# Attention sum kept on VectorE in four short instructions, and TensorE's values step moved in between single score steps

## The chip, the cores and the metric

One Trainium2 chip, one core. The time is that of one execution on the device in microseconds (us), the median of the runs shown.

## The reference, cut to what matters

Two graph layers run on x of shape (8, 2048, 256). The change touches only the first, an attention with 4 heads of 64 columns in which the softmax is taken over chunks of 256 nodes, and the results of the 8 chunks are added:

```python
q, k, v = (x @ W.T + b) per head                       # 4 heads of 64
kc, vc = k and v in 8 chunks of 256 nodes
scores = einsum('bhnd,bhjcd->bhnjc', q, kc) / 8
scores = clip(scores, -10, 10); scores = where(mask == 0, -10, scores)
attn = softmax(scores, axis=-1)                        # over the 256 of a chunk
ctx = einsum('bhnjc,bhjcd->bhnd', attn, vc)            # sums over the 8 chunks j
out = layernorm(ctx @ Wo.T + bo + x)
```

The input x of this layer is itself a layernorm with relu, and the layer's result is added to x. The second layer (a graph attention with leaky relu) follows when the first has ended, in its own block, and no line of it is changed.

## The kernel before, in words

Layer 0 runs over 8 batches; each batch is 4 strips (NS = 4) of 512 rows, and each strip is 32 steps (STEPS = 32): step i is chunk c = i // 4 with head h = i % 4. There are 32 strips in all, 1024 steps. Five instruction streams run beside each other, each in the order in which it is written, and pass work on by semaphores:

- TensorE `scores(s, i)` (L652, L653): 4 matmuls of 128x512 into one of 3 PSUM slots (`slot`). Each value of q and k is held as a high and a low part.
- ScalarE (L802): exp over the slot, 128x1024, in place.
- VectorE `clip(s, i)` (L938): the clip and mask of 128x1024 from the slot to `probs` (4 buffers), which frees the slot.
- TensorE `values(s, i)` (L665): 32 matmuls of 128x66 into `outs` (2 buffers in PSUM). One column is the softmax's denominator.
- VectorE `invert` (L944): the reciprocal of the denominators, into `inv`, and `scale` (L952, L958): `outs` times `inv`. For the first chunk (c == 0) the product goes straight to `ctx_sum`, for the other 28 steps of a strip to `parts` (4 buffers).
- GpSimd `add_part` (L494): adds `parts` to `ctx_sum`, 28 times a strip, in between the seven instructions of `finish` (L486), which normalise the strip before.

VectorE's loop has iterations 0 to 34 in a strip: iteration i does `invert(i - 3)`, `scale(i - 3)`, then `clip(i)`, then side work: the copy of the turned sum (`copy_turned`, L902) in iteration 1, `close` (L910) in iteration 3, its statistics (L920, L925) in iteration 6, layernorm work for the next batch in iterations 18 to 25 (L847, L855, L859), relu (L864) in 26 and 29, and the queries of the next strip (`queries`, L894) in 30 and 31.

TensorE's order before: two score steps, then two values steps (`values` of i - 3 and i - 2 after each odd i), so the values come in runs of 64 matmuls. At the start of a strip come `turn` (L613, transposes of the sum of the strip before) ahead of step 2 and `project` (L625) ahead of step 4; at its end the queries of the next strip (L602), after steps 30 and 31, and then `values` of 28 to 31. The high and low parts of q reach their second place by DMAs (`copy_queries`, L379) that wait for VectorE's `queries`, and `scores` of steps 0 and 2 wait for them. In the last strip of a batch the keys (L583, L874), values (L594, L882) and queries of the next batch come instead.

`values(s, i)` waits for `clip(s, i)` and, because `outs` has two buffers, for `scale(s, i - 2)`. `scores` waits for the `clip` that frees its slot, three uses before.

Of the kernel before, what the change touches and what calls it, by code (L numbers as in the profile page):

```python
# [18 lines left out]
ALU = mybir.AluOpType  # L19
# [9 lines left out]
P = 128  # L29
B, N, F = 8, 2048, 256  # L30
H, D = 4, 64
# [7 lines left out]
NS = N // STRIP  # L39
IT = STRIP // P  # L40
# [36 lines left out]
PROBS = 4  # L77
LAG = 2
OUTS = 2
PARTS = 4  # L80
STRIP_ADDS = STEPS - H
TURN_AT = 2
W_AT = 4
BACK = LAG + 1
# [92 lines left out]
def layer0_block(nc, x, adj, wq_t, bq, wk_t, bk, wv_t, bv, wo_t, bo, gamma, beta, w, a, x1, mask_dram, s_dram, d_dram, both):  # L177
    with ExitStack() as ctx:
# [47 lines left out]
        probs = sb("probs", [P, PROBS, JC, STRIP])  # L226
        inv = sb("inv", [P, 2, IT])
        ctx_sum = sb("ctx_sum", [P, IT, H, D])
        parts = sb("parts", [P, PARTS, IT, D])
        ctx_t = sb("ctx_t", [P, KC, STRIP])  # L230
        y = sb("y", [P, IT, F])
        y_stats = sb("y_stats", [P, IT, 6])
# [33 lines left out]
        probs_used = sem("probs_used")  # L266
        inv_done = sem("inv_done")
        ctx_scaled = sem("ctx_scaled")
        ctx_added = sem("ctx_added")
        y_stats_done = sem("y_stats_done")  # L270
        y_moments_done = sem("y_moments_done")
        y_chain = sem("y_chain")
# [20 lines left out]
        def used(b, kind, *name):  # L293

            place = USES[kind][name]
            skipped = 2
            if kind == FIRST:
                skipped = sum(place >= USES[kind][(gone, 0)] for gone in ("turn", "project"))
            return b * BATCH_USES + PROLOGUE_USES - skipped + place

        def spot(kind, *name):

            return slots[used(0, kind, *name) % SLOTS]
# [122 lines left out]
        def _(pool):  # L426
# [58 lines left out]
                        pool.wait_ge(y_chain, g * Y_CHAIN + k)  # L485
                    nc.gpsimd.tensor_tensor(dst, a, c, op).then_inc(y_chain, 1)  # L486

            def add_part(b, s, i):

                g = b * NS + s  # L490
                pool.wait_ge(ctx_scaled, OUTS + g * STEPS + i + 1)
                if i >= 2 * H:
                    pool.wait_ge(ctx_added, g * STRIP_ADDS + i - 2 * H + 1)
                nc.gpsimd.tensor_tensor(ctx_sum[:, :, i % H, :], ctx_sum[:, :, i % H, :], parts[:, i % PARTS, :, :],  # L494
                                        ALU.add).then_inc(ctx_added, 1)

            def batch(b, kind):
                first, last = kind == FIRST, kind == LAST
                for s in range(NS):
                    has_before = s > 0 or not first  # L500
                    before = (b, s - 1) if s > 0 else (b - 1, NS - 1)
                    if has_before:
                        finish(*before, 0, 3)
                    for i in range(H, STEPS):
                        add_part(b, s, i)
                        if has_before and i - H + 3 < Y_CHAIN:
                            finish(*before, i - H + 3, i - H + 4)
                        if s == 0 and not first and i in (21, 24):
                            pair = (i - 21) // 3
                            pool.wait_ge(norm_res_done, 2 * (b - 1) + pair + 1)  # L510
                            residual(b * T_USES + T_USES - 1 + pair, hs[:, (NS - 1) * IT + 2 * pair:(NS - 1) * IT + 2 * pair + 2, :])
                        if s == NS - 1 and last and i == H + Y_CHAIN - 2:
                            pool.wait_ge(y_chain, (b * NS + s) * Y_CHAIN)
                            nc.gpsimd.memset(q_near[:, :, :, D], 1.0)
                            nc.gpsimd.memset(q_far[:, :, :, D], 1.0)
                        if s == NS - 1 and last and i in (STATS1_AT[0][-1] + 1, STATS1_AT[1][-1] + 1):
                            half = i > STATS1_AT[1][-1]
                            inverse_std((B - 1) * NS + 2 + half, slice(half * NT // 2, (half + 1) * NT // 2))
                        if s == 0 and not last and i == 23:
                            inverse_std(b * NS + 2, tiles(NS - 1))  # L520
                        if s > 0 and not last:
                            if i == 17:
                                inverse_std(b * NS + s + 2, tiles(s - 1))
                            if i + BACK - 1 in T_AT:
                                pair = T_AT.index(i + BACK - 1)
                                pool.wait_ge(slot_filled, used(b, kind, "t", s - 1, pair) + 1)
                                residual((b + 1) * T_USES + 2 * (s - 1) + pair + 1,
                                         hs[:, (s - 1) * IT + 2 * pair:(s - 1) * IT + 2 * pair + 2, :])
# [18 lines left out]
        def _(pe):  # L547
# [58 lines left out]

            def turn(g, use, slot):

                pe.wait_ge(ctx_added, (g + 1) * STRIP_ADDS)
                fill(use)  # L610
                for c in range(KC):
                    for q in range(IT):
                        last = nc.tensor.transpose(slot[:, c, q * P:(q + 1) * P],  # L613
                                                   ctx_sum[:, q, 2 * c:2 * c + 2, :].rearrange("p h d -> p (h d)"),
                                                   ident[:, :])
                last.then_inc(slot_filled, 1)
# [23 lines left out]
            def batch(b, kind):  # L640
# [29 lines left out]

                for s in range(NS):
                    has_before = s > 0 or not first
                    for i in range(STEPS):
                        if i == TURN_AT and has_before:
                            turn(b * NS + s - 1, used(b, kind, "turn", s), spot(kind, "turn", s))
                        if i == W_AT and has_before:
                            project(used(b, kind, "turn", s), used(b, kind, "project", s), spot(kind, "project", s))
                        scores(s, i)
                        if i in t_pairs(s) and not last:
                            strip, pair = t_pairs(s)[i]  # L680
                            order = strip + 1 if strip < NS - 1 else 0
                            src = ahead if strip == NS - 1 else hs[:, tiles(strip), :]
                            transposes(src[:, 2 * pair:2 * pair + 2, :], T_USES * (b + 1) + 2 * order + pair + 1,
                                       used(b, kind, "t", strip, pair), spot(kind, "t", strip, pair))
                        if i in Q_AT and s < NS - 1:
                            qu = Q_AT.index(i)
                            queries(s + 1, qu, used(b, kind, "q", s + 1, qu), spot(kind, "q", s + 1, qu))
                        if i in T1_AT and s == NS - 1 and last:
                            pair = T1_AT.index(i)
                            transposes(ahead[:, pair % 2 * 2:pair % 2 * 2 + 2, :], T_USES * B + pair + 1,  # L690
                                       used(b, kind, "t1", pair), spot(kind, "t1", pair))
                        if i in P1_AT and s == NS - 1 and last:
                            pair = P1_AT.index(i)
                            project1(used(b, kind, "t1", pair), used(b, kind, "p1", pair), spot(kind, "p1", pair))
                        if i % 2 == 1 and i >= 2 * LAG - 1:
                            values(s, i - 2 * LAG + 1)
                            values(s, i - 2 * LAG + 2)
                    for i in range(STEPS - LAG, STEPS):
                        if s == NS - 1 and not last:
                            qu = i - (STEPS - LAG)  # L700
                            keys(0, qu, used(b, kind, "t", 0, 1), used(b, kind, "k", 0, qu), spot(kind, "k", 0, qu))
                        values(s, i)
                if not last:
                    for s, hp in k_order()[H // 2:]:
                        keys(s, hp, used(b, kind, "t", s, 1), used(b, kind, "k", s, hp), spot(kind, "k", s, hp))
# [134 lines left out]
        def _(dve):  # L840
# [87 lines left out]
            def batch(b, kind):  # L928
# [17 lines left out]
                def scale(s, i):  # L946

                    g = b * NS + s
                    c, h = divmod(i, H)
                    dve.wait_ge(inv_done, g * STEPS + i + 1)  # L950
                    if c == 0:
                        nc.vector.tensor_tensor(ctx_sum[:, :, h, :], outs[i % OUTS][:, :, 0:D],  # L952
                                                inv[:, i % 2, :].unsqueeze(2).to_broadcast([P, IT, D]),
                                                ALU.mult).then_inc(ctx_scaled, 1)
                        return
                    if s > 0 or kind != FIRST or i >= H + PARTS:
                        dve.wait_ge(ctx_added, g * STRIP_ADDS + i - H - PARTS + 1)
                    nc.vector.tensor_tensor(parts[:, i % PARTS, :, :], outs[i % OUTS][:, :, 0:D],  # L958
                                            inv[:, i % 2, :].unsqueeze(2).to_broadcast([P, IT, D]),
                                            ALU.mult).then_inc(ctx_scaled, 1)  # L960

                def next_strip(s, i):

# [934 lines left out]
```

## Time and profile before

| | |
|---|---|
| median of 3 runs | 4348.82 us (4343.52 to 4352.05) |
| profiled execution's own time | 4348.82 us |
| span of the profiled execution | 4347.0 us |
| mean granted TensorE clock | 0.989 of full speed |
| layer 0 ends, layer 1 begins | about 2870 us |
| busy: TensorE, VectorE, ScalarE, GpSimd | 4092.1, 3646.0, 2945.7, 1355.4 us |

The shares are of the whole span. What the change touches lies in the first 2870 us, where a strip repeats 32 times, so it is best read in stretches of one strip.

### The profile page before, as it was taken

The numbers are of one execution on the slowest core, as the hardware profiler recorded it, in microseconds if no ns is written. First come the engines' busy times: TensorE is split into PE (matmuls) and PEld (weight loads), VectorE is DVE, ScalarE is ACT, GpSimd is POOL, SyncE is SP. The second block draws the span as 40 slices with busy tenths as digits, with TensorE's granted clock in tenths as the row PEclk, the third lists the DMA queues.
The fourth block names the chain that finished last, engine by engine and source line by source line (L and its number), as shares of the span: only waits on it lengthen the run. The fifth ranks groups of instructions, "written<-read, shape, count | busy, mean of one in ns | idle before, by whom it ended". The sixth has DMA issues, their size and how long they took to land. (4 is left out here: it accounts for less than half of the span.)

```text
span 4347.0 us, 168533 instructions
## 1 busy us (share of the span) xinstructions
PE 4092.1 (94%) x72733; PEld 3499.6 (81%) x72733; DVE 3646.0 (84%) x7040; ACT 2945.7 (68%) x3317; POOL 1355.4 (31%) x1509
## 2 busy tenths in 40 slices
PE   6999999999999999999999999869999999999998
PEld 4777777777777777777777777759999999999998
DVE  5787888788778787788788878769999999999998
ACT  5555555555555555555555555459999999999997
POOL 4344354344345354354345434310101000010000
PEclk9999999999999999999999999989999999999999
DMA  5100110101011001011001010141212212122121
GB/s 126 55 26 21 36 32 22 36 22 32 27 31 31 27 22 31 22 36 31 22 27 31 21 31 25 36 112 38 85 30 81 78 38 83 29 85 74 36 73 37
DMA packets 174051, 188.97 MB, mean 43 GB/s; under 512 B 7520, under 2 KB 157408, under 8 KB 173152
## 3 DMA queue, kind: packets, MB, share of 16 engines
q1 hardware_dynamic: 166192, 159.49, 13.1%
q0 software_dynamic: 7088, 18.36, 1.8%
q8 instruction: 587, 9.62, 0.9%
q14 instruction: 184, 1.51, 0.1%
HBM read 110.43 MB, written 38.03 MB: 34 GB/s over the span
## 5 line engine op out<-in xcount | busy, mean ns | idle before, releaser
L802 ACT ACTIVATE slot<-slot,shift 128x1024 f32<-128x1024 f32 x1024 | 1080.0, 1085 | 1064.7 <-PE slot L653 1063.1
L938 DVE SCALAR_TENSOR_TENSOR probs<-slot,bound 128x1024 f32<-128x1024 f32 x1024 | 1244.6, 1218 | 183.7 <-ACT slot L802 179.4
L665 PEld LDWEIGHTS outs<-v_s,probs 128*64 128x64 f32 x32768 | 1012.5, 137 | 281.6 <-issue 157.5
L665 PE MATMUL outs<-v_s,probs 128*64 128x66 f32 x32768 | 1093.9, 224 | 83.1 <-DVE parts L958 80.5
L1572 ACT ACTIVATE u<-s_all,d_sign 128x1024 bf16<-128x1024 f32 x1024 | 1117.5, 1138 | 57.3 <-PE sums L1473 40.9
L652 PE MATMUL slot<-q_hl,k_hl 128*128 128x512 f32 x2048 | 884.1, 432 | 43.8 <-DVE probs L938 36.4
L494 POOL TENSOR_TENSOR ctx_sum<-ctx_sum,parts 128x256 f32<-128x256 f32 x896 | 650.3, 736 | 754.7 <-DVE parts L958 754.3
L653 PE MATMUL slot<-q_hl,k_hl 128*128 128x512 f32 x2048 | 811.0, 396 | 0.0
L1469 PE MATMUL sums<-x_mixed,u 128*128 128x130 f16 x8192 | 785.9, 219 | 4.2 <-issue 4.1
L1473 PE MATMUL sums<-x_mixed,mask 128*128 128x65 f16 x8192 | 759.5, 193 | 6.7 <-issue 6.7
L1704 DVE TENSOR_TENSOR u<-u,mask 128x1024 f16<-128x1024 bf16 x1024 | 689.7, 684 | 78.3 <-ACT u L1572 69.4
L1464 PE MATMUL sums<-x_plain,u 128*128 128x65 f16 x16384 | 608.1, 194 | 56.6 <-DVE u L1713 53.8
L1473 PEld LDWEIGHTS sums<-x_mixed,mask 128*128 128x128 f16 x8192 | 640.7, 98 | 7.7 <-issue 7.7
L1464 PEld LDWEIGHTS sums<-x_plain,u 128*128 128x128 f16 x16384 | 562.1, 98 | 68.3 <-issue 38.7
L1469 PEld LDWEIGHTS sums<-x_mixed,u 128*128 128x128 f16 x8192 | 534.4, 97 | 18.7 <-issue 5.1
L652 PEld LDWEIGHTS slot<-q_hl,k_hl 128*128 128x128 f32 x2048 | 387.2, 189 | 176.9 <-DVE probs L938 68.7
L958 DVE TENSOR_TENSOR parts<-outs,inv 128x256 f32<-128x256 f32 x896 | 380.0, 424 | 100.6 <-POOL ctx_sum L494 10.3
L653 PEld LDWEIGHTS slot<-q_hl,k_hl 128*128 128x128 f32 x2048 | 389.1, 190 | 70.0 <-issue 4.3
L1397 POOL TENSOR_TENSOR mean_neg<-moments,neg_one 128x4 f32<-128x4 f32 x28 | 27.1, 967 | 1113.6 <-DVE moments L1641 1113.6
L1713 DVE TENSOR_TENSOR u<-mask,u 128x1024 f16<-128x1024 f16 x512 | 351.6, 687 | 0.0
L764 ACT ACTIVATE bound<-mask,low 128x1024 f32<-128x1024 uint8 x256 | 293.6, 1147 | 7.7 <-DVE probs L938 6.5
L486 POOL TENSOR_TENSOR y_rstd<-y_moments,eps_s 128x4 f32<-128x4 f32 x32 | 6.5, 202 | 805.6 <-DVE y_moments L925 805.6
(157 smaller groups left out, 3845.3 us busy)
## 6 DMA issues: line engine op xcount, KB each, us to landing
q_hl<-q_hl SPq DMA_DIRECT2D x128, 256.0 KB, 3.7
s_all<-s_turned SPq DMA_DIRECT2D x64, 512.0 KB, 5.6
x_q_s<-in_x SPq DMA_DIRECT2D x32, 512.0 KB, 4.8
x<-y SPq DMA_DIRECT2D x32, 512.0 KB, 3.2
t_o_s<-x SPq DMA_DIRECT2D x16, 1024.0 KB, 5.5
out<-t_o_s SPq DMA_DIRECT2D x16, 1024.0 KB, 6.6
x_q_s<-x SPq DMA_DIRECT2D x28, 512.0 KB, 6.0
probs<-in_adj POOLq DMA_DIRECT2D x12, 512.0 KB, 5.6
```

Source lines behind the costliest of these rows:

```text
L494: nc.gpsimd.tensor_tensor(ctx_sum[:, :, i % H, :], ctx_sum[:, :, i % H, :], parts[:, i % PARTS, :, :], ALU.add).then_inc(ctx_added, 1)
L652: nc.tensor.matmul(slot[:, r, :], kt, q_hl[:, h, 0, :], start=True, stop=False)
L653: end = nc.tensor.matmul(slot[:, r, :], kt, q_hl[:, h, 1, :], start=False, stop=True)
L665: end = nc.tensor.matmul(outs[i % OUTS][rows_of, q, 0:V_COLS], probs[:, i % PROBS, r, q * P + g * D:q * P + (g + 1) * D], v_s[:, c * JC + ...
L802: nc.scalar.activation(slot[:, :, :], slot[:, :, :], ACT.Exp, bias=shift[:, 0:1], scale=SCALE).then_inc(act_done, 1)
L938: nc.vector.scalar_tensor_tensor(probs[:, i % PROBS, :, :], spot(kind, "step", s, i)[:, :, :], P_LOW, bound[:, (i // H) % 2, :, :], ALU.ma ...
L958: nc.vector.tensor_tensor(parts[:, i % PARTS, :, :], outs[i % OUTS][:, :, 0:D], inv[:, i % 2, :].unsqueeze(2).to_broadcast([P, IT, D]), AL ...
L1464: last = nc.tensor.matmul(group[:, side * E1:(side + 1) * E1], left, x_plain[:, h, j // 2, part, :], start=(j == 0 and t % PER_BANK == 0 a ...
L1469: nc.tensor.matmul(group[:, :], u[:, n % RING, cols], x_mixed[:, h, j // 2, 2 * part:2 * part + 2, :].rearrange("p k e -> p (k e)"), start ...
L1473: last = nc.tensor.matmul(group[:, E1:SUM_W], mask16[:, j, i0 + t * P:i0 + (t + 1) * P], x_mixed[:, h, j // 2, 4 + part, :], start=False, ...
L1572: nc.scalar.activation(cond[:, n % RING, :], s_all[:, m % HALVES, :], ACT.Relu, bias=d_sign[:, j, h:h + 1], scale=SIGN_SCALE).then_inc(con ...
L1704: nc.vector.tensor_tensor(u[:, n % RING, :], cond[:, n % RING, :], mask16[:, j, first:first + HALF], ALU.min).then_inc(u_made, 1)
```

## The change

GpSimd's `add_part` with the `parts` buffers and its semaphore goes. For c > 0 VectorE now multiplies by `inv` and adds to `ctx_sum` itself, in one instruction for each of the 4 row tiles, since the scalar operand has one value per partition. On TensorE each values step follows its own score step with a lag of 2 instead of coming in pairs, and step 0 of the next strip is issued ahead of the last values step of a strip.

```diff
-            def add_part(b, s, i):
-
-                g = b * NS + s
-                pool.wait_ge(ctx_scaled, OUTS + g * STEPS + i + 1)
-                if i >= 2 * H:
-                    pool.wait_ge(ctx_added, g * STRIP_ADDS + i - 2 * H + 1)
-                nc.gpsimd.tensor_tensor(ctx_sum[:, :, i % H, :], ctx_sum[:, :, i % H, :], parts[:, i % PARTS, :, :],
-                                        ALU.add).then_inc(ctx_added, 1)
...
             def turn(g, use, slot):
 
-                pe.wait_ge(ctx_added, (g + 1) * STRIP_ADDS)
+                pe.wait_ge(ctx_scaled, OUTS + (g + 1) * STEPS)
...
-                    for i in range(STEPS):
+                    for i in range(STEPS + LAG):
...
-                        scores(s, i)
+                        if i < STEPS and not (i == 0 and s > 0):
+                            scores(s, i)
+                        if i == STEPS + LAG - 1 and s < NS - 1:
+                            scores(s + 1, 0)
...
-                        if i % 2 == 1 and i >= 2 * LAG - 1:
-                            values(s, i - 2 * LAG + 1)
-                            values(s, i - 2 * LAG + 2)
-                    for i in range(STEPS - LAG, STEPS):
-                        if s == NS - 1 and not last:
-                            qu = i - (STEPS - LAG)
-                            keys(0, qu, used(b, kind, "t", 0, 1), used(b, kind, "k", 0, qu), spot(kind, "k", 0, qu))
-                        values(s, i)
+                        if STEPS - 1 <= i < STEPS - 1 + Q_USES:
+                            qu = i - (STEPS - 1)
+                            if s == NS - 1 and not last:
+                                keys(0, qu, used(b, kind, "t", 0, 1), used(b, kind, "k", 0, qu), spot(kind, "k", 0, qu))
+                        if i >= LAG:
+                            values(s, i - LAG)
...
-                    if s > 0 or kind != FIRST or i >= H + PARTS:
-                        dve.wait_ge(ctx_added, g * STRIP_ADDS + i - H - PARTS + 1)
-                    nc.vector.tensor_tensor(parts[:, i % PARTS, :, :], outs[i % OUTS][:, :, 0:D],
-                                            inv[:, i % 2, :].unsqueeze(2).to_broadcast([P, IT, D]),
-                                            ALU.mult).then_inc(ctx_scaled, 1)
+                    dve.wait_ge(ctx_scaled, OUTS + g * STEPS + i - H + 1)
+                    for q in range(IT):
+                        op = nc.vector.scalar_tensor_tensor(ctx_sum[:, q, h, :], outs[i % OUTS][:, q, 0:D],
+                                                            inv[:, i % 2, q:q + 1], ctx_sum[:, q, h, :], ALU.mult, ALU.add)
+                    op.then_inc(ctx_scaled, 1)
```

## Rows read from the trace of the kernel before

**Rows 1.** The page, part 1: busy time of each engine over the span

```profile
PE 4092.1 (94%) x72733; PEld 3499.6 (81%) x72733; DVE 3646.0 (84%) x7040; ACT 2945.7 (68%) x3317; POOL 1355.4 (31%) x1509
```

**Rows 2.** Two strips: length, then busy time of PE, PEld, DVE, ACT, POOL, clock

```profile
1640.80:1719.75 78.95, 74.98 (x1194) 60.39 (x1192) 64.99 (x128) 45.06 (x44) 38.97 (x43) 1.00 0.11 29
1719.75:1822.00 102.25, 100.59 (x1277) 76.24 (x1276) 81.01 (x158) 52.98 (x57) 38.94 (x43) 1.00 0.06 18
```

**Rows 3.** Waits of VectorE in the strip 1640.8 to 1719.75: us, times, longest

```profile
DVE probs L938 <- ACT slot L802: 4.7, 9, 1.7
DVE y L910 <- PE slot L625: 2.9, 1, 2.9
DVE inv L944 <- PE outs L665: 1.4, 2, 0.8
DVE q_hl L894 <- ACT q_hl L773: 1.0, 1, 1.0
DVE parts L958 <- POOL ctx_sum L494: 0.5, 1, 0.5
```

**Rows 4.** Timeline of VectorE inside a strip: start, duration, instruction

```profile
1232.81 0.15 DVE L944 RECIPROCAL inv<-outs 128x4 f32<-128x4 f32 x1
...
1234.56 0.17 DVE L944 RECIPROCAL inv<-outs 128x4 f32<-128x4 f32 x1
1234.86 0.42 DVE L958 TENSOR_TENSOR parts<-outs,inv 128x256 f32<-128x256 f32 x1
1235.20 1.22 DVE L938 SCALAR_TENSOR_TENSOR probs<-slot,bound 128x1024 f32<-128x1024 f32 x1
1236.33 0.17 DVE L944 RECIPROCAL inv<-outs 128x4 f32<-128x4 f32 x1
...
1280.41 0.17 DVE L944 RECIPROCAL inv<-outs 128x4 f32<-128x4 f32 x1
```

**Rows 5.** Timeline of TensorE: two steps at a time, then a single score step

```profile
1730.54 0.50 PE L652 MATMUL slot<-q_hl,k_hl 128*128 128x512 f32 x1
...
1732.60 2.09 PE L665 MATMUL outs<-v_s,probs 128*64 128x66 f32 x64
1734.62 0.50 PE L652 MATMUL slot<-q_hl,k_hl 128*128 128x512 f32 x1
...
1741.55 0.50 PE L652 MATMUL slot<-q_hl,k_hl 128*128 128x512 f32 x1 [0.18 <-DVE probs L938]
...
1742.67 2.09 PE L665 MATMUL outs<-v_s,probs 128*64 128x66 f32 x64
```

**Rows 6.** Timeline of TensorE at a strip's end: the last, single values step

```profile
1713.84 1.15 PE L665 MATMUL outs<-v_s,probs 128*64 128x66 f32 x32 [2.16 <-DVE parts L958]
1714.92 0.50 PE L652 MATMUL slot<-q_hl,k_hl 128*128 128x512 f32 x1
```

**Rows 7.** Groups of VectorE instructions: count, busy us, mean ns of one

```profile
L874 DVE SCALAR_TENSOR_TENSOR k_hl<-slot,bk_s,k_hl 64x512 fp32r<-64x512 f32 x112 | 83.9, 749 | 30.2 <-ACT k_hl L757 29.4
...
L1764 DVE SCALAR_TENSOR_TENSOR t<-t 128x512 f32<-128x512 f32 x64 | 44.0, 688 | 0.0
...
L1141 DVE TENSOR_SCALAR y<-y,y_moments,y_rstd 128x256 f32<-128x256 f32 x4 | 1.4, 407 | 1.4 <-POOL y_rstd L486 1.4
```

**Rows 8.** Timeline of VectorE: instructions back to back, outside the strips' inside

```profile
1799.10 1.51 DVE L874 SCALAR_TENSOR_TENSOR k_hl<-slot,bk_s,k_hl 64x512 fp32r<-64x512 f32 x2 [0.20 <-ACT k_hl L757]
...
2865.60 1.38 DVE L1141 TENSOR_SCALAR y<-y,y_moments,y_rstd 128x256 f32<-128x256 f32 x4 [1.41 <-POOL y_rstd L486]
...
2875.82 0.23 DVE L1660 TENSOR_TENSOR z<-sd,d_top 128x64 f32<-128x64 f32 x1
2875.96 0.22 DVE L1661 TENSOR_TENSOR d_rel<-sd,d_top 128x64 f32<-128x64 f32 x1
```

**Rows 9.** The page, part 5: GpSimd's addition and what feeds it

```profile
L494 POOL TENSOR_TENSOR ctx_sum<-ctx_sum,parts 128x256 f32<-128x256 f32 x896 | 650.3, 736 | 754.7 <-DVE parts L958 754.3
...
L958 DVE TENSOR_TENSOR parts<-outs,inv 128x256 f32<-128x256 f32 x896 | 380.0, 424 | 100.6 <-POOL ctx_sum L494 10.3
```

**Rows 10.** The page, part 6: the copies of the queries, us to landing

```profile
q_hl<-q_hl SPq DMA_DIRECT2D x128, 256.0 KB, 3.7
```

More of the change, by code:

```diff
@@ L79 @@
 OUTS = 2
-PARTS = 4
-STRIP_ADDS = STEPS - H
 TURN_AT = 2
@@ L228, in layer0_block @@
         ctx_sum = sb("ctx_sum", [P, IT, H, D])
-        parts = sb("parts", [P, PARTS, IT, D])
         ctx_t = sb("ctx_t", [P, KC, STRIP])
@@ L268, in layer0_block @@
         ctx_scaled = sem("ctx_scaled")
-        ctx_added = sem("ctx_added")
         y_stats_done = sem("y_stats_done")
@@ L504, in batch @@
                     for i in range(H, STEPS):
-                        add_part(b, s, i)
                         if has_before and i - H + 3 < Y_CHAIN:
```

## The prediction

> **What bounds the kernel now.** I read the page's busy times first: TensorE is busy for 94% of the span, VectorE for 84%, GpSimd for 31% [rows 1]. These are means over two layers, and the change is all in layer 0, so the next view is the table of stretches with one strip in each. A plain strip takes 78.95 us, with TensorE busy for 74.98 and VectorE for 64.99; the strip that ends in the next batch's keys and values takes 102.25 [rows 2]. The list of VectorE's waits in the plain strip then says who is ahead of whom: 10.5 us of waits (4.7 + 2.9 + 1.4 + 1.0 + 0.5), of which only 0.5 are for GpSimd [rows 3]. Last I read the timeline inside the strip. VectorE's step is 1.77 us from one reciprocal to the next: 0.30 to the scaling, 0.34 from there to the clip, 1.13 from the clip on [rows 4]. TensorE's pair of steps is 2.06 us for two score steps and 2.02 for two values steps, 4.08, so 2.04 a step [rows 5]. So TensorE sets the pace, and VectorE has 0.27 us to spare in each step. That margin is what the change spends. GpSimd isn't a bound: its addition sat idle for 754.7 us waiting for VectorE, against 10.3 us the other way round [rows 9].
>
> I split the strip in two. The inside is iterations 7 to 29 of VectorE, 23 steps, from 1232.81 to 1280.41, which is 47.6 us [rows 4]. VectorE's own work in it is 23 x 1.77 = 40.7, and about 4.15 of side work (layernorm statistics and four normalisations in iterations 18 to 25, two relus), together 44.9; the other 2.7 are waits. The boundary, iteration 30 to the close's statistics in iteration 6, is the rest: 78.95 - 47.6 = 31.35.
>
> **The addition on VectorE.** Removed from VectorE for each of 28 steps a strip: one 128x256 multiplication that takes 0.34 us to the next start [rows 4]. Added: four multiply-adds of 128x64 with `inv` as a scalar operand read per partition. The trace has no such instruction, so I bound it. Its duration: the instruction of the same kind on 512 elements with such a scalar (keys, PSUM input) takes 749 ns, the one without it 688, so the scalar and the PSUM input cost about 0.06 [rows 7]. A two-input instruction of 128x64 takes 0.22 [rows 8], with the 0.06 it is 0.28. What counts is start to start:
>
> - Low end: 0.14, the distance of two 128x64 instructions without a scalar operand [rows 8]. The next starts 0.08 before the last ends.
> - High end: 0.28, no overlap at all, as in the keys, where two instructions of 749 ns take 1.51 together [rows 7, 8].
> - Between: four in a row with two such scalars, of 407 ns each, take 1.38 in all, so (1.38 - 0.407) / 3 = 0.324 start to start: again 0.08 of overlap, scalars or not [rows 7, 8]. That gives 0.28 - 0.08 = 0.20.
>
> I take 0.20. The four additions are nearest to the row of four in a row, all on the same partitions; the keys' two instructions read and write different halves of the partitions. Four starts cost 0.80 in the place of 0.34: +0.46 a step, and VectorE's step becomes 1.13 + 0.30 + 0.80 = 2.23 us. The low end gives 1.13 + 0.30 + 0.56 = 1.99, the high end 1.13 + 0.30 + 1.12 = 2.55.
>
> The keys' 1.51 is where the Trainium skill bears on the choice. VectorE: DVE Perf Modes, section "Two Vector instructions with no wait between them", says that an instruction is held until all earlier ones have finished when an input or output starts in another group of 32 partitions than the last one did in that memory. By that rule, to which the keys' row agrees, the four new ones, which all start at partition 0, aren't held and the sum stands at 0.20; if it were the scalar that held them, it would be the high end. The same page's section on the TRN2 errata gives 120 + FD cycles at 0.96 GHz for an input from PSUM, which makes an estimate of 0.19 us for each of the four and 0.77 together; it speaks against cutting one instruction in four.
>
> The new wait, for the sum of the same head four steps back, is long met. It takes the place of the wait for GpSimd, so the number of waits ahead of the scaling, and the 0.30, stay. What is queued behind on VectorE is the clip, and behind that the scores' slot and the values.
>
> **The addition off GpSimd.** 650.3 us of work leave GpSimd [rows 9]. That gives back the 0.5 us a strip that VectorE waited [rows 3], which I have counted as gone, and nothing else on the path: `turn` waited for the last addition with two score steps in front of it on TensorE.
>
> **TensorE's order.** Before, runs of 8 score matmuls and 64 values matmuls: 2.06 + 2.02. After, runs of 4 and 32. The trace has both: a single score step lasts 1.12 to the values' start (1741.55 to 1742.67) [rows 5], a single values step 1.08 to the next score (1713.84 to 1714.92) [rows 6]. So 2.20 a step against 2.04: each change of run costs 0.08 to 0.09, and each of some 15 pairs of a strip now has two more, +0.16 a step, about +4.9 a strip. TensorE would be the bound again at the low end of VectorE's cost; at 2.23 it lies just under it. The lockstep closes at that: `values(i)` may start after scaling i - 2, its 1.08 and the score's 1.12 are 2.20, and the next scaling comes 2.23 later; exp (1.1) has over 1 us to spare.
>
> **Inside of a strip.** 23 x 2.23 + 4.15 = 55.45 against 47.6: **+7.85**. The waits of 2.7 are used up, which is why it is less than 23 x 0.46 = 10.6.
>
> **Boundary.** VectorE has five more scalings of the new kind in it (steps 27 to 31): 31.35 + 5 x 0.46 = 33.65. Waits that go: for ScalarE's queries 1.0 (VectorE is later, ScalarE isn't), about 1.1 of the 1.4 for the values of steps 28 to 31, because step 28 is issued before the queries rather than behind them, and 1.7 for the first exp of the new strip. The last is the hoisted score step: on TensorE it fills the 2.16 us for which the last values step waited for VectorE [rows 6]. It needs the queries' copy, 3.7 us after VectorE's first `queries` [rows 10], and that is about 4 us after the first and before the last values step can start, so it fits, with the copy as the last thing that it waits for. The wait of 2.9 for `project` stays: its order against steps 0 to 4 is the same. So 33.65 - 3.8 = 29.85: **-1.5**. A plain strip becomes 85.3, **+6.35**.
>
> **Sum.** 24 plain strips x 6.35 = 152. The 7 strips that end in keys have no hoisted step, and their last additions lie beside ScalarE's work for the keys: +7.5 each, 52. The very last strip carries layer 1's first projections, and there VectorE often waits for values, which now come sooner; 28 x 0.46 = 12.9 at most and nothing at least, I take 6. Together +210. The profiled execution's own time is 4348.8, the median too, so 4348.8 + 210 = 4559; I say **4560 us** (+4.8%). Layer 1 doesn't change.
>
> **The rivals.**
>
> 1. *The short instructions cost the low end.* VectorE's step is 1.99 and TensorE's 2.20 sets the pace. Inside: 23 x 2.20, two transposes of 0.6 and a little side work beyond the pace, about 52.3, +4.7; boundary about -1.5. +3.2 x 32 = +100: **4450**. For it: the 0.14 row. Against: that row has no scalar operand and no PSUM input.
> 2. *They don't overlap.* VectorE's step is 2.55: inside 23 x 2.55 + 4.15 = 62.8, +15.2, boundary 1.6 more than above, so about 0. +15.2 x 32 = +490: **4835**. For it: the keys' rows. Against: the four in a row.
> 3. *The other side: the boundary's waits go for good.* With spread values and a hoisted step, VectorE would lose all of its about 8 us of waits there (10.5 less the 2.7 inside). The boundary is then 31.35 + 5 x 0.46 - 8 = 25.7, -5.7. It decides only where the inside grows by less than 5.7, so at the low end (+4.7 inside, 24.1 at the boundary, -7.3): -2.6 x 32 = -80, **4265**. Against it: 2.9 of the 8 are for `project`, whose place doesn't move.
> 4. *The change doesn't do what it says.* The pair's rhythm was set by VectorE's lateness, single steps cost nothing and the additions hide in the margin of 0.27: **4349**. Against it: 0.46 is over 0.27, and even the low end adds 0.22.
>
> **How the numbers follow.** Forecast 0.68, its own range 4490 to 4650 (VectorE's start-to-start 0.17 to 0.24). Rival 1: 0.12. Rival 2: 0.12. Rival 3: 0.05. Rival 4: 0.03. The range takes in the first rival and goes half way to the second: 4440 to 4720. A difference of 0.2% is about what a measurement of this kernel can tell from no change: faster 0.05, same 0.03, slower 0.92.
>
> **What the profile after would show.** 3584 additions of 128x64 at about 280 ns, in fours of about 0.88 us, in the place of 896 x 424 ns; a step of 2.2 to 2.25 us between reciprocals; VectorE's busy time up by some 410 us to about 4050, GpSimd's down by 650 to about 705; values in runs of 32 with 1.08, scores in runs of 4 with 1.12; waits of VectorE for exp nearly gone inside the strip, the wait of 2.9 for `project` still there; TensorE waiting for the scaling in most steps. It would be wrong if the four start every 0.14 or 0.28 us, if the wait for the clip or the scaling costs more with four instructions ahead of it, or if TensorE's changes of run are cheaper than the single ones in the trace.

## The result and the profile after

The changed kernel takes **4496.36 us** (median of 4 runs, 4494.7 to 4497.06) against 4349.16 us before: a ratio of **1.0339, 95% interval 1.0322 to 1.0357**, so 147 us slower. 4560 us was forecast, with a range of 4440 to 4720.

The page of the changed kernel, busy time of each engine, then the groups of the values, the clip and the new additions:

```profile
PE 4246.6 (95%) x72733; PEld 3492.7 (78%) x72733; DVE 4024.7 (90%) x9728; ACT 2977.8 (66%) x3317; POOL 714.7 (16%) x613
...
L925 DVE SCALAR_TENSOR_TENSOR probs<-slot,bound 128x1024 f32<-128x1024 f32 x1024 | 1245.6, 1217 | 90.1 <-ACT slot L789 84.7
L651 PE MATMUL outs<-v_s,probs 128*64 128x66 f32 x32768 | 1179.5, 225 | 62.7 <-DVE ctx_sum L945 58.1
...
L945 DVE SCALAR_TENSOR_TENSOR ctx_sum<-outs,inv,ctx_sum 128x64 f32<-128x64 f32 x3584 | 769.6, 278 | 31.7
```

Against [rows 1], VectorE is busy for 379 us more, GpSimd for 641 us less, and TensorE for 155 us more although it runs the same 72733 matmuls. The last is the first sign that the order of the matmuls has a price. The additions take 278 ns each, where the multiplication before took 424 once [rows 9].

A plain strip, in the table of stretches (length, then busy time of PE, PEld, DVE, ACT, POOL, clock), and VectorE's waits in it:

```profile
1272.50:1356.40 83.90, 80.38 (x1195) 60.29 (x1196) 76.84 (x212) 46.16 (x44) 19.28 (x15) 1.00 0.10 27
```

```profile
DVE y L897 <- PE slot L611: 2.5, 1, 2.5
DVE probs L925 <- ACT slot L789: 1.4, 4, 0.5
DVE q_hl L881 <- ACT q_hl L760: 1.0, 2, 0.8
DVE inv L931 <- PE outs L651: 0.6, 1, 0.6
```

The strip is 5.0 us longer than the one of [rows 2]. Of the 10.5 us of waits in [rows 3], 5.5 are left: those for exp are down from 4.7 to 1.4, the one for GpSimd is gone, the one for `project` has stayed and so has the one for the queries. TensorE is busy for 80.4 of 83.9, 5.4 more than before: it is VectorE and TensorE that both got more to do.

Inside the strip, the timeline of VectorE (start, duration, instruction). The first and last rows are the ends of iterations 7 to 29, as in [rows 4]:

```profile
1288.86 0.15 DVE L931 RECIPROCAL inv<-outs 128x4 f32<-128x4 f32 x1
...
1301.51 0.17 DVE L931 RECIPROCAL inv<-outs 128x4 f32<-128x4 f32 x1
1301.71 0.86 DVE L945 SCALAR_TENSOR_TENSOR ctx_sum<-outs,inv,ctx_sum 128x64 f32<-128x64 f32 x4
1302.49 1.21 DVE L925 SCALAR_TENSOR_TENSOR probs<-slot,bound 128x1024 f32<-128x1024 f32 x1
1303.62 0.17 DVE L931 RECIPROCAL inv<-outs 128x4 f32<-128x4 f32 x1
...
1341.76 0.17 DVE L931 RECIPROCAL inv<-outs 128x4 f32<-128x4 f32 x1
```

The reader is to see three distances. Four additions take 0.78 to the clip, (0.86 - 0.278) / 3 = 0.194 start to start, for a forecast of 0.20. The step is 2.11, not 2.23, because the reciprocal is now followed after 0.20 us, not after the 0.30 of [rows 4]. And the inside takes 52.9 us, for 47.6 before and 55.45 forecast.

The same stretch on TensorE:

```profile
1302.10 0.50 PE L638 MATMUL slot<-q_hl,k_hl 128*128 128x512 f32 x1
...
1303.23 1.15 PE L651 MATMUL outs<-v_s,probs 128*64 128x66 f32 x32
1304.32 0.50 PE L638 MATMUL slot<-q_hl,k_hl 128*128 128x512 f32 x1
```

A score step of 1.13 and a values step of 1.09, 2.22 together, beside 2.04 a step in [rows 5]. Bare, this is longer than VectorE's 2.11. But VectorE's side work comes on top of its steps: 52.9 / 23 = 2.30 us a step over the whole inside. Which of the two sets the pace is read from the busy times of the inside (stretches as above, first the kernel before, then the changed one) and from TensorE's waits in the changed one:

```profile
1232.81:1280.41 47.60, 46.62 (x802) 38.14 (x801) 42.45 (x86) 28.74 (x28) 32.52 (x35) 1.00 0.08 25
```

```profile
1288.86:1341.76 52.90, 50.86 (x803) 38.41 (x802) 51.94 (x156) 30.12 (x28) 19.28 (x15) 1.00 0.07 22
```

```profile
PE outs L651 <- DVE ctx_sum L945: 1.4, 4, 0.7
PE slot L588 <- DVE probs L925: 0.4, 1, 0.4
```

VectorE is busy for 51.94 of the 52.90, and its own list of waits for this stretch is empty. So VectorE sets the pace of the whole inside, with TensorE close behind it.

The starts of `copy_turned` in one batch of the loop give the strips' lengths, plain ones first, the one with the keys last: 78.8, 78.9, 78.9 and 108.5 us before (1483.1 to 1828.2), 83.8, 83.9, 84.1 and 112.4 after (1552.9 to 1917.1). So +5.0 for a plain strip, +3.9 for the one with the keys, +19.1 for this batch. The last strip of layer 0 went from 102.5 to 105.9 us.

### The profile page after: what moved, and what is told of

It is laid out like the page before. It is cut to its first block and busy times, and to the rows that moved or that the text cites. A ratio compares the mean times of both kernels' runs of the same rounds, so it can differ in the third digit from the quotient of the medians.

```text
span 4491.0 us, 168889 instructions
## 1 busy us (share of the span) xinstructions
PE 4246.6 (95%) x72733; PEld 3492.7 (78%) x72733; DVE 4024.7 (90%) x9728; ACT 2977.8 (66%) x3317; POOL 714.7 (16%) x613
## 5 line engine op out<-in xcount | busy, mean ns | idle before, releaser
L789 ACT ACTIVATE slot<-slot,shift 128x1024 f32<-128x1024 f32 x1024 | 1113.5, 1088 | 1184.5 <-PE slot L639 1176.2
L651 PEld LDWEIGHTS outs<-v_s,probs 128*64 128x64 f32 x32768 | 1042.2, 137 | 450.5 <-issue 271.3
L651 PE MATMUL outs<-v_s,probs 128*64 128x66 f32 x32768 | 1179.5, 225 | 62.7 <-DVE ctx_sum L945 58.1
L638 PE MATMUL slot<-q_hl,k_hl 128*128 128x512 f32 x2048 | 919.7, 449 | 59.1 <-DMA q_hl<-q_hl 35.9
L639 PE MATMUL slot<-q_hl,k_hl 128*128 128x512 f32 x2048 | 812.6, 397 | 0.0
L945 DVE SCALAR_TENSOR_TENSOR ctx_sum<-outs,inv,ctx_sum 128x64 f32<-128x64 f32 x3584 | 769.6, 278 | 31.7
L931 DVE RECIPROCAL inv<-outs 128x4 f32<-128x4 f32 x1024 | 175.6, 171 | 28.7 <-PE outs L651 26.9
```

The lines of the kernel that those rows point to most:

```text
L638: nc.tensor.matmul(slot[:, r, :], kt, q_hl[:, h, 0, :], start=True, stop=False)
L639: end = nc.tensor.matmul(slot[:, r, :], kt, q_hl[:, h, 1, :], start=False, stop=True)
L651: end = nc.tensor.matmul(outs[i % OUTS][rows_of, q, 0:V_COLS], probs[:, i % PROBS, r, q * P + g * D:q * P + (g + 1) * D], v_s[:, c * JC + ...
L789: nc.scalar.activation(slot[:, :, :], slot[:, :, :], ACT.Exp, bias=shift[:, 0:1], scale=SCALE).then_inc(act_done, 1)
L945: op = nc.vector.scalar_tensor_tensor(ctx_sum[:, q, h, :], outs[i % OUTS][:, q, 0:D], inv[:, i % 2, q:q + 1], ctx_sum[:, q, h, :], ALU.mul ...
```

## The experiments

Eleven kernels ran. "Batch" below is the mean length of the six batches of the loop in the trace, from the starts of `copy_turned`: 345.5 us before and 364.7 with the whole change. Single batches of one trace differ by 2 to 4 us. Each gain or loss is against the kernel before as it ran beside that experiment, 4349.4 to 4352.5 us.

### The order alone, the additions alone

**order_only**: the kernel before with the change's loop on TensorE, and nothing else of it.

```diff
-                    for i in range(STEPS):
+                    for i in range(STEPS + LAG):
...
+                        if i == STEPS + LAG - 1 and s < NS - 1:
+                            scores(s + 1, 0)
...
-                        if i % 2 == 1 and i >= 2 * LAG - 1:
-                            values(s, i - 2 * LAG + 1)
-                            values(s, i - 2 * LAG + 2)
+                        if i >= LAG:
+                            values(s, i - LAG)
```

> The kernel before with the change's whole TensorE order (single score and values steps, step 0 of the next strip ahead of the last values step) while GpSimd still adds. Theory A, the slower of two engines sets each stretch: TensorE's single steps last 2.21 us where the pairs last 2.04, and VectorE's 1.77 hides under them with its side work; inside of a strip 23 x 2.21 + 1.2 for two transposes = 52.0 against 47.6, boundary 1 to 2 us shorter, about +3 a strip, 4445 us. Rival B, VectorE's additions carry the whole cost: the order alone costs nothing and gives the boundary's 1.5 us a strip, 4300 to 4349 us.

Measured: 4431.87 us, 1.0177 (1.016 to 1.0194), batch 356.2. Theory A, 13 us under its 4445: the mean inside of a plain strip is 50.5 us, not 52.0. GpSimd still adds, VectorE has time to spare, and yet the kernel is 79 us slower: here it is the reciprocals that follow TensorE, 2.21 to 2.22 us apart, as the timeline of VectorE in order_only shows.

```profile
1278.43 0.17 DVE L945 RECIPROCAL inv<-outs 128x4 f32<-128x4 f32 x1
...
1280.64 0.17 DVE L945 RECIPROCAL inv<-outs 128x4 f32<-128x4 f32 x1
...
1282.86 0.17 DVE L945 RECIPROCAL inv<-outs 128x4 f32<-128x4 f32 x1
```

**adds_only**: the kernel before with the additions on VectorE, and TensorE's order as it was.

```diff
-                    nc.vector.tensor_tensor(parts[:, i % PARTS, :, :], outs[i % OUTS][:, :, 0:D],
...
+                    for q in range(IT):
+                        op = nc.vector.scalar_tensor_tensor(ctx_sum[:, q, h, :], outs[i % OUTS][:, q, 0:D],
+                                                            inv[:, i % 2, q:q + 1], ctx_sum[:, q, h, :], ALU.mult, ALU.add)
```

> The kernel before with VectorE's four additions in the place of GpSimd's, and TensorE's order as it was, in pairs. Theory A: VectorE's step is 2.11 and longer than TensorE's 2.04; inside 23 x 2.11 + 4.15 = 52.7, +5.1; the boundary's five new scalings at 0.34 more add 1.7 less what its waits take in, together +5 to +6.5 a strip, 4510 to 4555 us, so slower than the whole change at 4496. Rival C, TensorE's order carries the cost and the additions lie in VectorE's margin: 4349 to 4380 us.

Measured: 4550.43 us, 1.0451 (1.0433 to 1.0468), batch 371.0. Theory A. This is slower than the whole change, so with the additions in place the new order is worth 54 us, while without them it costs 79. TensorE in adds_only, with values in pairs:

```profile
1219.92 1.15 PE L651 MATMUL outs<-v_s,probs 128*64 128x66 f32 x32 [0.15 <-DVE ctx_sum L944]
1222.03 1.15 PE L651 MATMUL outs<-v_s,probs 128*64 128x66 f32 x32 [0.96 <-DVE ctx_sum L944]
```

The second values step of a pair waits 0.96 us for the additions of the step two before. Where VectorE is late, a pair doesn't run as a pair: TensorE stands idle inside it. That single steps would fill this time with a score step is a guess, and the next kernels show that it is worth nothing.

### Which part of the order

Both kernels keep pairs inside the strip and take only the strip's end from the change: steps 28 to 31 one at a time behind the queries, and step 0 of the next strip ahead of the last values step. In **edge_only** GpSimd adds, in **adds_pairs_in** VectorE does.

```diff
-                        if i >= LAG:
+                        if i >= STEPS - LAG:
                             values(s, i - LAG)
+                        elif i % 2 == 1 and i >= 2 * LAG - 1:
+                            values(s, i - 2 * LAG + 1)
+                            values(s, i - 2 * LAG + 2)
```

> The kernel before with GpSimd's addition and pairs inside the strip, and only the strip's end in the new order: values of steps 28 to 31 one at a time behind the queries, and step 0 of the next strip ahead of the last values step. Theory A: the inside stays at 47.6, the boundary loses 1.5 to 3 us of waits, less about 0.9 where the turn of the sum now waits for GpSimd's last addition: 4260 to 4320 us. Rival D, the new order is worth nothing at the boundary (VectorE waits for project anyway): 4345 to 4360 us.

> The whole change, but with pairs inside the strip; its end stays in the new order. Theory A: inside VectorE's 2.11 sets the pace, 52.7 where the whole change has 52.9, so 4485 to 4500 us, the same as the whole change. Rival C, the single steps are what costs: they go inside the strip, and it falls to 4349 to 4380 us.

Measured: edge_only 4334.56 us, 0.995 (0.9933 to 0.9966), batch 344.5; adds_pairs_in 4481.64 us, 1.0287 (1.027 to 1.0304), batch 363.3. The second is under the whole change by 15 us and just below what theory A gave (4485 to 4500). So the single steps inside gain nothing where VectorE adds, and cost 15 us; where GpSimd adds they cost 97, the difference of order_only and edge_only. The inside says why: 52.8 us on the mean in adds_pairs_in and in adds_only, 53.0 in the whole change, so VectorE's pace hides most of TensorE's longer step. With adds_only beside it, the order at the strip's end is worth 69 us there. The first gains 18 us but misses its range (4260 to 4320) by 15: in the loop a batch is only 1.0 us shorter. Its trace on TensorE shows two waits that stand there now:

```profile
1277.70 0.50 PE L652 MATMUL slot<-q_hl,k_hl 128*128 128x512 f32 x1 [1.35 <-DMA q_hl<-q_hl]
...
1278.83 1.15 PE L665 MATMUL outs<-v_s,probs 128*64 128x66 f32 x32
...
1281.77 1.09 PE L613 MATMUL slot<-ident,ctx_sum 128*128 128x128 f32 x8 [0.67 <-POOL ctx_sum L494]
```

The hoisted score step waits 1.35 us for the queries' copy, with the last values step behind it, and the turn waits 0.67 us for GpSimd's last addition.

**edge_q29** tries whether that copy is what holds it.

```diff
-Q_AT = (STEPS - 2, STEPS - 1)
+Q_AT = (STEPS - 3, STEPS - 1)
```

> The kernel edge_only with the first of the two query groups of the next strip one step earlier, after step 29 in the place of 30, on all engines. Theory A: in edge_only TensorE waits 1.35 us at the strip's end for the queries' copy, with the last values step behind it; one step earlier the copy lands 2 us earlier and that wait goes; 0.5 to 1.3 us in each of 24 strips, 4300 to 4325 us. Rival I, the last values step waits for VectorE's scaling as long anyway: 4330 to 4340 us, as edge_only.

Measured: 4333.25 us, 0.9958 (0.9946 to 0.997). The rival holds: no gain over edge_only. The wait for the copy is gone. In its place the last values step waits for VectorE, as the rows show, and the matmuls of the queries wait for the clip, 1.2 us:

```profile
1282.11 1.15 PE L665 MATMUL outs<-v_s,probs 128*64 128x66 f32 x32 [0.64 <-DVE parts L962]
...
1285.06 1.09 PE L613 MATMUL slot<-ident,ctx_sum 128*128 128x128 f32 x8 [0.66 <-POOL ctx_sum L494]
```

### What the four short instructions cost

**adds_half** is adds_pairs_in with two of the four instructions. The sums of two of the four row tiles are left out for 28 of 32 steps.

```diff
-                    for q in range(IT):
+                    for q in range(IT // 2):
```

> The kernel adds_pairs_in with only two of the four multiply-adds, so the sums of two of the four row tiles are left out for 28 of 32 steps. Theory A, the cost is the start-to-start time of the short instructions: VectorE's step falls by 2 x 0.193 from 2.11 to 1.72, below TensorE's 2.04, and the inside of a strip goes back to about 47.6; with no wait of the turn for GpSimd it ends a little below edge_only's 4335: 4300 to 4335 us. Rival E, what costs is the dependency of the addition on VectorE (the step that waits for its own sum, and values that wait for it), not the number of instructions: 4440 to 4480 us, near adds_pairs_in.

Measured: 4307.6 us, 0.99 (0.9884 to 0.9916). Theory A: half of the instructions take away all of the cost, 174 us, since the other half fits under TensorE's step. The dependency of one of VectorE's steps on the last is still there, so it is the number of instructions that costs.

**adds_imm** is adds_only with a constant in the place of the scalar per partition, which leaves the normalisation out for 28 of 32 steps.

```diff
-                                                            inv[:, i % 2, q:q + 1], ctx_sum[:, q, h, :], ALU.mult, ALU.add)
+                                                            1.0, ctx_sum[:, q, h, :], ALU.mult, ALU.add)
```

> The kernel adds_only with a constant 1.0 in the place of the scalar operand from inv in the four additions, so the normalisation is left out for 28 of 32 steps; reciprocal and waits stay. Theory A with the price from the rows before: each instruction falls from 278 to about 220 ns and from 0.193 to about 0.135 start to start, VectorE's step from 2.11 to 1.88, below TensorE's 2.04, and the time from 4550 to 4370 to 4410 us. Rival F, reading PSUM or the in-place sum sets the 0.193 and the scalar costs nothing: 4540 to 4555 us.

Measured: 4404.76 us, 1.0124 (1.0109 to 1.014), 146 us less than adds_only. The group and the timeline of VectorE:

```profile
L944 DVE SCALAR_TENSOR_TENSOR ctx_sum<-outs,ctx_sum 128x64 f32<-128x64 f32 x3584 | 553.2, 217 | 30.8
```

```profile
1254.80 0.17 DVE L930 RECIPROCAL inv<-outs 128x4 f32<-128x4 f32 x1
1255.00 0.62 DVE L944 SCALAR_TENSOR_TENSOR ctx_sum<-outs,ctx_sum 128x64 f32<-128x64 f32 x4
1255.54 1.22 DVE L924 SCALAR_TENSOR_TENSOR probs<-slot,bound 128x1024 f32<-128x1024 f32 x1
1256.67 0.17 DVE L930 RECIPROCAL inv<-outs 128x4 f32<-128x4 f32 x1
```

217 ns each and (0.62 - 0.217) / 3 = 0.134 start to start, so the scalar operand costs 0.06 us in both, as the prediction had worked out from [rows 7, 8]; the step is 1.87 us. So an input from PSUM and the sum in place cost nothing beyond the 0.14 of the prediction's low end, and the scalar is what lifts it to 0.194.

### The 0.30 between reciprocal and scaling

The prediction kept it, and it fell to 0.20. In the kernel before, the last batch, which is written out behind the loop, already had the shorter distance (timeline of VectorE before):

```profile
2770.94 0.15 DVE L944 RECIPROCAL inv<-outs 128x4 f32<-128x4 f32 x1
2771.13 0.42 DVE L958 TENSOR_TENSOR parts<-outs,inv 128x256 f32<-128x256 f32 x1
```

In that batch the counts that VectorE waits for are constants. (The first batch, written out ahead of the loop, has 0.21 too.) In the loop they are worked out from the batch number. **wait_early** moves the wait for GpSimd ahead of the reciprocal; **base32** leaves every wait in its place and counts GpSimd's additions 32 a strip in the place of 28.

```diff
                 def invert(s, i):
+                    g = b * NS + s
+                    if i >= H and (s > 0 or kind != FIRST or i >= H + PARTS):
+                        dve.wait_ge(ctx_added, g * STRIP_ADDS + i - H - PARTS + 1)
```

```diff
-STRIP_ADDS = STEPS - H
+STRIP_ADDS = STEPS
...
-                                        ALU.add).then_inc(ctx_added, 1)
+                                        ALU.add).then_inc(ctx_added, 1 + H * (i == STEPS - 1))
```

> The kernel before with one line moved: VectorE's wait for GpSimd's addition stands ahead of the reciprocal rather than ahead of the scaling; nothing else. Theory G, the 0.30 from reciprocal to scaling holds 0.09 of handling a second wait, which a place ahead of the reciprocal hides under the clip: reciprocal to scaling 0.21, VectorE's step 1.68 where it isn't waiting; the time moves little, 4325 to 4352 us, because TensorE sets the pace with 2.04 and only the stretches with side work gain. Rival H, the 0.09 belongs to the instruction (the write to parts): 0.30 stays, 4345 to 4360 us.

> The kernel before with GpSimd's additions counted 32 a strip in the place of 28 (the last of a strip counts 5), so that the count that VectorE waits for is the strip's number times 32 plus a constant, as in its wait for the reciprocal; place and order of all waits stay. Theory J, the 0.09 us between reciprocal and scaling is the working out of a second, different count inside the batch loop, since in the last batch, where counts are constants, two waits take 0.20: reciprocal to scaling 0.21 in the loop as well, time 4320 to 4352 us. Rival K, it is the second wait for another engine's semaphore: 0.30 stays, 4345 to 4360 us.

Measured: wait_early 4317.93 us, 0.9923 (0.9907 to 0.9938), batch 342.3; base32 4334.59 us, 0.9965 (0.9955 to 0.9975), batch 344.3. Both theories, G and J, give the right distance. wait_early's time lies 7 us below the range of G (4325 to 4352), and why it gains 32 us where base32 gains 15 wasn't tried. The timelines of VectorE in the loop, wait_early first:

```profile
1251.17 0.17 DVE L947 RECIPROCAL inv<-outs 128x4 f32<-128x4 f32 x1
1251.38 0.42 DVE L959 TENSOR_TENSOR parts<-outs,inv 128x256 f32<-128x256 f32 x1
```

```profile
1243.33 0.17 DVE L944 RECIPROCAL inv<-outs 128x4 f32<-128x4 f32 x1
1243.54 0.42 DVE L958 TENSOR_TENSOR parts<-outs,inv 128x256 f32<-128x256 f32 x1
1243.88 1.21 DVE L938 SCALAR_TENSOR_TENSOR probs<-slot,bound 128x1024 f32<-128x1024 f32 x1
1245.01 0.17 DVE L944 RECIPROCAL inv<-outs 128x4 f32<-128x4 f32 x1
```

0.21 and a step of 1.68, with two waits in their old places. So neither the second wait nor GpSimd's semaphore as such costs the 0.09; it goes with how the count is worked out. The program's list of VectorE's instructions, cut here to names and waits, says how. In the loop of the kernel before, most steps have a register instruction between the two, and it carries the wait for the reciprocal, so that it can start only when the reciprocal has ended:

```
L944 RECIPROCAL inv<-outs 128x4 [waits probs_used]
L957 REGISTER_ALU [waits inv_done]
L958 TENSOR_TENSOR parts<-outs,inv 128x256 [waits ctx_added]
```

The views of the profile leave register instructions out, but the trace holds them. Behind the reciprocal that starts at 1236.33 [rows 4] and ends at 1236.50, one runs from 1236.54 to 1236.58, and the scaling starts at 1236.62. In the six batches of the loop 648 of the 672 scalings into `parts` have one ahead of them, and start 0.30 us (median) after the reciprocal; the other 24 have none, and start after 0.21. So the two distances stand in one and the same kernel.

With base32 most of the register instructions are gone, as the two counts share what is worked out; 72 of the 672 scalings keep theirs, and their 0.30:

```
L944 RECIPROCAL inv<-outs 128x4 [waits probs_used]
L958 TENSOR_TENSOR parts<-outs,inv 128x256 [waits ctx_added,inv_done]
```

wait_early has none between the two. Nor has the change, which did this unmeant: its new wait counts VectorE's scalings, 32 a strip.

### A version that beats both

**edge_base32** and **edge_early** are edge_only with the diff of base32 and of wait_early.

> The kernel edge_only (new order at the strip's end alone, GpSimd adds) with the count of 32 of base32. If the two gains add and J holds, edge_only's 4335 less some 20 to 30 us where VectorE's side work sets the pace: 4295 to 4330 us. With K it is edge_only's 4335.

> The kernel edge_only with VectorE's wait for GpSimd's addition ahead of the reciprocal, as in wait_early. The gains of 15 us for the order at the strip's end and 32 us for the wait's place were measured apart; if they add, 4295 to 4310 us, the fastest correct version. If both shorten the same stretch of VectorE's work: 4315 to 4335 us.

Measured: edge_base32 4302.95 us, 0.9895 (0.9879 to 0.9912); edge_early 4301.41 us, 0.9897 (0.9881 to 0.9914). Both compute the whole of the reference, some 1% under the kernel before and 4.3% under the change. With wait_early the gain, 48 us, is about the sum of the parts, 18 and 32 us. With base32 it is 46 us, over the sum of 18 and 15 by 13; the intervals of the three are 4 to 7 us wide to each side, so this is barely more than noise, and it wasn't followed up.

## Why the prediction was right, and where it wasn't

The sign and the mechanism held: more short instructions on VectorE than its margin of 0.27 us could take. The forecast was 64 us high, 211 for 147, and its terms were not all right.

- **Price of one addition: right.** 278 ns and 0.194 start to start, for 280 and 0.20. adds_half shows that the cost goes with the number of instructions, adds_imm that the scalar operand is 0.06 of each. The Trainium skill's rule on held instructions (VectorE: DVE Perf Modes, section "Two Vector instructions with no wait between them") agrees with the trace: the four instructions on the same partitions aren't held, with the scalar operand (0.194 for a duration of 0.278) or without it (0.134 for 0.217). The estimate of 0.19 from the same page's section on the TRN2 errata is met by 0.194 only by chance: it goes by the elements and the input from PSUM alone, and adds_imm, with the same elements and the same input, took 0.134.
- **VectorE's step: mis-sized, 2.11 for 2.23.** The step of the prediction that failed is "the number of waits ahead of the scaling, and the 0.30, stay". The number stayed and the 0.30 didn't: it is 0.20. It held 0.09 of working out a count behind the reciprocal, which wait_early and base32 took out of the kernel before as well; the other 0.02 are the four additions, 0.78 for 0.80. Over 23 steps inside a strip the 0.12 are 2.8 us: 23 x 2.11 + 4.15 = 52.7, measured 52.9, forecast 55.45.
- **Which engine sets the pace: VectorE, as forecast, but by less.** TensorE's 2.20 was right (2.22; order_only shows that it costs 79 us alone, and takes 50.5 us for an inside). VectorE's bare step of 2.11 is shorter than that, and by the prediction's own sum TensorE would then have set the pace. It didn't: with side work VectorE's step is 2.30 on the mean, it has no listed wait inside the strip, and adds_pairs_in, where TensorE's step is 2.04 again, has almost the same inside (52.8 for 53.0). The prediction compared bare steps. "TensorE waiting for the scaling in most steps" isn't there: 1.4 us in 4 waits of a strip.
- **Boundary: -0.4 for -1.5.** 83.9 - 52.9 = 31.0 for 31.35 before. The five scalings cost 0.34 each rather than 0.46, which is 0.6 us in its favour, and still less was won: the wait of 1.0 for the queries didn't go; why wasn't tried. The long wait for the first exp of the new strip (1.7) went as forecast in the strip shown, 0.8 of the 1.4 for the values went where 1.1 was forecast, and `project` stayed with 2.5. Over all 18 plain strips of the loop the boundary is 0.5 us shorter: 1.7 more for the scalings, and less waiting for exp (1.3), the values (0.7) and `project` (0.4), with 0.2 in neither.
- **The copy of the queries: as forecast, and not free.** The hoisted score step waits for it, 1.34 us in the changed kernel, with the last values step behind it:

```profile
1350.57 0.50 PE L638 MATMUL slot<-q_hl,k_hl 128*128 128x512 f32 x1 [1.34 <-DMA q_hl<-q_hl]
...
1351.70 1.15 PE L651 MATMUL outs<-v_s,probs 128*64 128x66 f32 x32
```

  edge_q29 took that wait away in edge_only and gained nothing, as the values step then waits for VectorE.
- **Sum.** 24 x 5.0 + 7 x 3.9 + 3.4 = 151 for the measured 147, against 24 x 6.35 + 7 x 7.5 + 6. The strips with the keys were over-sized most: over the six of the loop their inside grew by 4.3 us, and the rest, with the keys in it, not at all (58.7 us both times), for a forecast of 7.5 together.
- **Rivals.** The low end (4450) is nearer to the measured 4496 in number, 46 us off for the forecast's 64, but that is luck: it had the price of an addition wrong, and TensorE as the engine that sets the pace. The held instructions (4835) and the unchanged kernel (4349) are out. The rival on the other side is out for the change, but edge_only shows its germ: the strip's end alone, without additions and single steps, does gain.

## What to carry to other kernels

Work out the step of every engine that the change touches, with side work and without, before naming the bound: here VectorE's bare 2.11 is under TensorE's 2.22, and its 2.30 with side work over it. Two changes on different engines don't add: 79 and 198 us alone, 147 together, since VectorE's pace hides most of TensorE's longer step, and the order at the strip's end gains 69. Cutting one wide instruction in four short ones to get a scalar per partition costs a start for each; here 0.78 us for 0.34. And where a step has a gap between two dependent instructions, look whether a register instruction stands in it: a count with the same multiplier as its neighbour's, or a wait moved ahead of the first instruction, took 0.09 us out of nearly every step.

## What the runs showed of the hardware

- In these additions of 128x64 a per-partition scalar operand costs VectorE 0.06 us an instruction, in duration (278 against 217 ns) and start to start (0.194 against 0.134).
- TensorE takes longer where runs of unlike matmuls change more often: 1.13 + 1.09 us for single steps of 4 x (128x512) and 32 x (128x66), against 2.06 + 2.02 for two of each [rows 5], 0.18 a step. What in the change of run takes the time wasn't tried.
- A wait in a loop can cost 0.09 us where a register instruction for its count has to follow the end of the instruction before (0.30 against 0.21), and nothing visible where it hasn't: 648 and 24 scalings of the kernel before.
